# Masked attention and the last expert phase of a transformer kernel run as one pipeline of joint steps

## The chip, the cores and the metric

The kernel runs on one core of a Trainium2 chip. The metric is the device time of one execution in microseconds. Three executions of the kernel before took 1880.29, 1882.85 and 1883.6 us, with a median of 1882.85.

## The reference

The input is x of shape (128, 64, 128), that is 8192 tokens of width 128, with a context of the same shape. Eight sublayers are added to x one after another. Six of them are untouched here. The last two are:

```
q = layernorm(x) @ Wq.T + bq
x = x + softmax(q @ ctx.T / sqrt(128) + mask) @ ctx          # within each batch of 64 tokens
h = layernorm(x)
scores = relu(h @ W1 + b1) @ W2 + b2                          # 16 experts
scores = scores * sigmoid(tanh(h @ Wg1 + bg1) @ Wg2 + bg2)
e = argmax(softmax(scores))
x = x + h * expert_scales[e] + expert_biases[e]
```

Just before them, x also takes in the outputs of the routed expert phase ahead, each row times its share.

## The kernel before

x stays in SBUF for the whole program as 64 tiles of 128 tokens. The work goes by blocks of TB = 4 tiles (512 tokens), so there are NB = 16 blocks. Each sublayer is a phase: a program for each engine, written out by hand, with semaphores between engines and a barrier of all engines after the phase. An engine runs its own instructions strictly in the order written, so the order of the calls in its `step` function sets what waits behind what.

Phase d (`phase_context_attention` with `projects_queries=True`, lines 819 to 1070) is the masked attention. For each block VectorE adds the returned rows of the routed phase (L1522), takes the statistics of the layernorm (L106, L112, L116), normalises (L151), evicts the queries with bias and scale (L1013), takes the negative row maximum of the scores (L1018), inverts the softmax sums (L1024), multiplies the probabilities by the inverses (L1026), and adds the attention's output to x (L1033). GpSimd raises the variance to the power of minus one half (L122). TensorE turns the normalised block (L158), projects queries (L888), adds the mask by a small matmul (L894) and makes the scores (L899), turns the probabilities (L907) and applies them to the context (L916). ScalarE copies turned blocks (L972, L980) and takes the exponentials with their sums (L964). SyncE loads the context, its transpose, the mask and the returned rows, two to four blocks ahead. The score bank is double (`bank_s`). In the steady state a step of VectorE holds the maximum of block s, the returned rows and norm of block s+2, the query of block s+1 and the residual of block s-1.

Phase e (`phase_expert_affine`, lines 1084 to 1277) starts after the barrier. TensorE turns the normalised block (L158), multiplies by W1 and Wg1 side by side (L1127), by W2 and Wg2 (L1133), turns the one-hot of the chosen expert (L1140) and selects the expert's scale and bias by eight matmuls against a table split in a high and a low part (L1146). ScalarE copies the turned blocks (L1165, L1181), applies relu and tanh (L1170, L1171), and the tanh of the gate (L1176). VectorE adds the router's bias and applies the gate (L1206 to L1217), finds the best expert (L1222, L1228, L1232), makes the one-hot in four pieces (L1236), and combines scale, bias and x (L1245, L1251, L1255). It takes the norm's statistics two blocks ahead and normalises one block ahead. The first two norms of phase e are begun in the last steps of phase d (`ahead.begin`, `ahead.follow`). SyncE stores each finished block. The expert banks are double (`bank_e`).

Both phases peel off the first four steps (two for ScalarE in phase e) and the last ones, and run the others in hardware loops (`run_fours`, `run_pairs`, `run_skewed`).

## Time and profile before

| what | value |
|---|---|
| median of 3 executions | 1882.85 us |
| the profiled execution | 1883.13 us |
| its span, first to last instruction | 1881.2 us |
| PE busy (share of the span) | 1441.6 us (77%) |
| DVE busy | 1305.0 us (69%) |
| ACT busy | 794.7 us (42%) |
| POOL busy | 774.9 us (41%) |
| mean granted TensorE clock | 0.829 |

PE is TensorE, PEld its weight loads, DVE VectorE, ACT ScalarE, POOL GpSimd and SP SyncE. A busy share is the part of the span in which an engine executed something.
### The profile page before, as it was taken

The numbers are of one execution on the slowest core, as the hardware profiler recorded it, in microseconds if no ns is written. First come the engines' busy times: TensorE is split into PE (matmuls) and PEld (weight loads), VectorE is DVE, ScalarE is ACT, GpSimd is POOL, SyncE is SP. The second block draws the span as 40 slices with busy tenths as digits, with TensorE's granted clock in tenths as the row PEclk, the third lists the DMA queues.
The fourth block names the chain that finished last, engine by engine and source line by source line (L and its number), as shares of the span: only waits on it lengthen the run. The fifth ranks groups of instructions, "written<-read, shape, count | busy, mean of one in ns | idle before, by whom it ended". The sixth has DMA issues, their size and how long they took to land. (4 is left out here: it accounts for less than half of the span.)

```text
span 1881.2 us, 37259 instructions
## 1 busy us (share of the span) xinstructions
PE 1441.6 (77%) x9237; PEld 1176.4 (63%) x9247; DVE 1305.0 (69%) x4524; ACT 794.7 (42%) x2015; POOL 774.9 (41%) x868
## 2 busy tenths in 40 slices
PE   4999979896999999977955555487444885877886
PEld 3788757775999999975633333376433663554554
DVE  3888777775555555548968887788774554786776
ACT  2777733332344444332337888554231331333222
POOL 1222146675344444331149999311664663111110
PEclk9999989998999999988975666598556997787555
DMA  6111001113211111114400000122211221331000
GB/s 224 40 41 43 12 22 43 42 43 86 68 52 53 51 52 52 48 50 122 130 6 1 0 0 0 34 90 84 85 47 57 73 73 61 102 101 40 24 33 34
DMA packets 95259, 104.33 MB, mean 55 GB/s; under 512 B 12756, under 2 KB 70758, under 8 KB 94280
## 3 DMA queue, kind: packets, MB, share of 16 engines
q1 hardware_dynamic: 78512, 67.66, 12.2%
q0 software_dynamic: 12928, 26.67, 4.3%
q10 hardware_dynamic: 3736, 9.07, 1.3%
q8 instruction: 30, 0.49, 0.1%
q14 instruction: 53, 0.43, 0.1%
HBM read 69.73 MB, written 33.62 MB: 55 GB/s over the span
## 5 line engine op out<-in xcount | busy, mean ns | idle before, releaser
L1945 POOL DMA_INDIRECT routed_back<-i_result,i_dest x140 | 136.2, 973 | 219.0 <-ACT i_result L2042 195.6
L2077 DVE TENSOR_TENSOR norm_rows<-norm_rows,i_bank_u 128x512 f32<-128x512 f32 x140 | 96.2, 687 | 162.7 <-ACT norm_rows L2033 162.7
L1428 POOL DMA_INDIRECT routed_rows_in<-norm_rows,f_row_slot x128 | 126.9, 991 | 66.7 <-issue 66.7
L2007 PE MATMUL i_bank_y<-down_sb,norm_rows 128*128 x1120 | 141.0, 280 | 3.7 <-issue 1.6
L2007 PEld LDWEIGHTS i_bank_y<-down_sb,norm_rows 128*128 128x128 f32 x1120 | 131.8, 194 | 11.2 <-issue 11.2
L2033 ACT ACTIVATE norm_rows<-i_bank_g 128x512 f32<-128x512 f32 x140 | 83.7, 598 | 113.9 <-PE i_bank_u L1996 113.9
L1996 PE MATMUL i_bank_g<-i_x_hi,i_mine 128*128 128x256 f32 x560 | 113.8, 296 | 2.5 <-DVE i_x_lo L2065 2.5
L1996 PE MATMUL i_bank_u<-i_x_hi,i_mine 128*128 128x256 f32 x560 | 107.4, 284 | 0.0
L2072 DVE CAST i_mine<-f_parts 128x2048 fp32r x70 | 85.7, 1225 | 9.5 <-PEq L1572 9.2
L1677 ACT ACTIVATE f_silu<-f_bank_g 128x512 f32<-128x512 f32 x64 | 38.2, 597 | 124.9 <-PE f_bank_u L1614 124.9
L1848 POOL DMA_INDIRECT routed_back<-j_result,j_dest x72 | 70.4, 978 | 46.1 <-issue 21.9
L1996 PEld LDWEIGHTS i_bank_g<-i_x_hi,i_mine 128*128 128x128 f32 x560 | 87.1, 193 | 3.3 <-DVE i_x_lo L2065 3.1
L1996 PEld LDWEIGHTS i_bank_u<-i_x_hi,i_mine 128*128 128x128 f32 x560 | 87.9, 193 | 0.0
L2042 ACT ACTIVATE i_result<-i_bank_y,i_dest 128x128 f32<-128x128 f32 x140 | 43.8, 364 | 102.9 <-PE i_bank_y L2007 102.9
L122 POOL TENSOR_TENSOR a_ln_rstd<-a_ln_var,minus_half 128x4 f32<-128x4 f32 x16 | 16.1, 1007 | 154.9 <-DVE a_ln_var L116 154.9
L1996 PE MATMUL i_bank_g<-i_x_lo,i_mine 128*128 128x256 f32 x280 | 79.7, 284 | 0.0
L1996 PE MATMUL i_bank_u<-i_x_lo,i_mine 128*128 128x256 f32 x280 | 79.5, 284 | 0.0
L2540 PE MATMUL h_bank_h<-h_ident,h_u 128*128 128x128 f16 x256 | 31.4, 299 | 62.3 <-ACT h_u L2595 59.2
L1428 POOL DMA_INDIRECT routed_rows_in<-norm_rows,g_row_slot x64 | 62.3, 973 | 40.0 <-DVE g_row_slot L1418 25.0
L1624 PE MATMUL f_bank_y<-down_sb,f_hid 128*128 128x128 f32 x512 | 71.2, 282 | 7.9 <-DVE f_hid L1760 7.7
L1624 PEld LDWEIGHTS f_bank_y<-down_sb,f_hid 128*128 128x128 f32 x512 | 63.8, 191 | 18.0 <-DVE f_hid L1760 15.4
L122 POOL TENSOR_TENSOR e_ln_rstd<-e_ln_var,minus_half 128x4 f32<-128x4 f32 x16 | 16.1, 1006 | 130.9 <-DVE e_ln_var L116 130.9
(416 smaller groups left out, 4576.6 us busy)
## 6 DMA issues: line engine op xcount, KB each, us to landing
i_rows<-routed_rows_in SPq DMA_DIRECT2D x70, 130.0 KB, 2.2
b_returned_y<-routed_back SPq DMA_DIRECT2D x32, 256.0 KB, 3.5
j_rows<-routed_rows_in SPq DMA_DIRECT2D x72, 64.5 KB
x_sb<-in_x SPq DMA_DIRECT2D x16, 256.0 KB, 2.7
a_ctxT<-in_ctxT SPq DMA_DIRECT2D x16, 256.0 KB, 2.7
b_ctxT<-in_ctxT SPq DMA_DIRECT2D x16, 256.0 KB, 2.8
c_ctxT<-in_ctxT SPq DMA_DIRECT2D x16, 256.0 KB, 2.7
c_ctx<-in_ctx SPq DMA_DIRECT2D x16, 256.0 KB, 2.8
```

The lines of the kernel that those rows point to most:

```text
L122: pool.tensor_tensor(self.rstd[:, :], self.var[:, :], self.res.minus_half[:, 0:TB], ALU.pow)\
L1428: pool.indirect_dma_start(out=self.r.rows_in, out_offset=bass.IndirectOffsetOnAxis(ap=index, axis=0), in_=rows[:, c, p, t, :], in_offset=N ...
L1624: op = pe.matmul(bank_y[:, bass.ts(t, P)], hid[:, c % 2, bass.ts(t, P)], down[:, SH, c, :], start=(c == 0 and t == 0), stop=(c == CH - 1), ...
L1677: act.activation(silu[:, c % 2, :], bank_g[c % 2][:, :], ACT.Silu).then_inc(silu_done, 1)
L1848: pool.indirect_dma_start(out=self.r.back, out_offset=bass.IndirectOffsetOnAxis(ap=self.dest[:, e:e + 1], axis=0), in_=self.result[:, q, : ...
L1945: pool.indirect_dma_start(out=routed.back, out_offset=bass.IndirectOffsetOnAxis(ap=dest[:, q, a, 0:1], axis=0), in_=result[:, q % 2, a, :] ...
L1996: op = pe.matmul(bank[k][:, bass.ts(a, WIDE)], mine[:, p, w, bass.ts(c, P)], x[:, p, :], start=(term == 0), stop=(term == 2))
L2007: op = pe.matmul(bank_y[p][:, bass.ts(a, D)], hid[:, p, c // 2, c % 2, bass.ts(a, P)], down[:, bass.ds(e, 1), c, :].rearrange("p a d -> p ...
L2033: act.activation(silu[:, k, :, :], bank_g[k][:, :].rearrange("p (a n) -> p a n", a=2), ACT.Silu).then_inc(silu_done, 1)
L2042: op = act.activation(result[:, p, a, :], bank_y[p][:, bass.ts(a, D)], ACT.Copy, scale=share[:, q, a, 1:2])
L2072: dve.tensor_copy(mine[:, p, :, :], parts[:, bass.ds(e, 1), :, :].rearrange("p e k n -> p (e k) n")).then_inc(mine_done, 1)
L2077: dve.tensor_tensor(hid[:, p, k, :, :], silu[:, k, :, :], bank_u[k][:, :].rearrange("p (a n) -> p a n", a=2), ALU.mult)\
```

## The change

Phases d and e become one phase, `phase_masked_attention_and_affine`, without a barrier between them. One step s handles several blocks at once: VectorE takes the maximum of block s, adds the returned rows and takes the front statistics of block s+3, adds the residual and takes the back statistics of block s-1, routes block s-3 and combines block s-4. The steps are written out, with no hardware loops: `run_steps` on VectorE and GpSimd from s = -3, on TensorE and ScalarE from -2.

Both norms share their statistics, moments and variance in one set of 2 x TB columns (`JointNorm`): the front norm's block in the first four, the back norm's in the last four. GpSimd computes the power, then the product of mean and rstd and its negative. ScalarE normalises with `Identity`, scale rstd and bias minus mean times rstd, one activation for each tile. The query eviction moves to ScalarE too, with a scaled bias column. The probabilities are not scaled: the residual multiplies the attention's output by the inverse sum and adds x in one instruction for each tile. The one-hot is one instruction for four tiles. In place of double score and expert banks there is one score bank and one pair of expert banks; `bank_q` serves queries and hidden units, and `bank_p` the turned probabilities, the turned back norm and the turned one-hots. The phase ahead of these is unchanged, but for the early norm of e, which is gone.

```diff
-    ln, ahead = (Norm(nc, ph, sem, res), res.early["e"]) if projects_queries else (res.early["c"], res.early["g"])
+    ln, ahead = (Norm(nc, ph, sem, res), None) if projects_queries else (res.early["c"], res.early["g"])
...
+class JointNorm:
...
+    def blocks(self, s):
+        return ([(s + 3, 0)] if s + 3 < NB else []) + ([(s - 1, TB)] if 1 <= s <= NB else [])
+    def columns(self, s):
+        firsts = [first for _, first in self.blocks(s)]
+        return slice(min(firsts), max(firsts) + TB) if firsts else None
+    def statistics(self, dve, s):
+        if not self.blocks(s):
+            return
+        for i, first in self.blocks(s):
+            for t in range(TB):
+                xt = self.res.x[:, bass.ds(i * TB + t, 1), :].rearrange("p a d -> p (a d)")
+                op = dve.bn_stats(self.stats[:, first + t, :], xt)
+        op.then_inc(self.stats_done, 1)
+    def aggregate(self, dve, s):
+        if not self.blocks(s):
+            return
+        dve.wait_ge(self.stats_done, s + 4)
+        after(dve, self.shift_done, s + 3)
+        for _, first in self.blocks(s):
+            for t in range(TB):
+                op = dve.bn_aggr(self.moments[:, first + t, :], self.stats[:, first + t, :])
+        op.then_inc(self.moments_done, 1)
+    def variance(self, dve, s):
+        c = self.columns(s)
+        if c is None:
+            return
+        dve.wait_ge(self.moments_done, s + 4)
+        dve.tensor_scalar(self.var[:, c], self.moments[:, c, 1], EPS, None, ALU.add).then_inc(self.var_done, 1)
+    def power(self, pool, s):
+        c = self.columns(s)
+        pool.wait_ge(self.var_done, s + 4)
+        after(pool, self.front_done, at_most(s + 3))
+        after(pool, self.back_done, s - 1)
+        pool.tensor_tensor(self.rstd[:, c], self.var[:, c], self.res.minus_half[:, c], ALU.pow).then_inc(self.rstd_done, 1)
+        pool.wait_ge(self.rstd_done, s + 4)
+        pool.tensor_tensor(self.shift[:, c], self.moments[:, c, 0], self.rstd[:, c], ALU.mult).then_inc(self.product_done, 1)
+        pool.wait_ge(self.product_done, s + 4)
+        pool.tensor_scalar(self.shift[:, c], self.shift[:, c], -1.0, None, ALU.mult).then_inc(self.shift_done, 1)
+    def powers(self, pool):
+        run_steps(lambda s, q, h: self.power(pool, s), -3, NB + 1)
+    def normalise(self, act, s, i, first, xhat, free_sem, free_count):
+        act.wait_ge(self.shift_done, s + 3)
+        after(act, free_sem, free_count)
+        for t in range(TB):
+            xt = self.res.x[:, bass.ds(i * TB + t, 1), :].rearrange("p a d -> p (a d)")
+            op = act.activation(xhat[:, t, :], xt, ACT.Identity, bias=self.shift[:, first + t:first + t + 1],
+                                scale=self.rstd[:, first + t:first + t + 1])
+        op.then_inc(self.back_done if first else self.front_done, 1)
...
+def phase_masked_attention_and_affine(nc, res, sem):
+    ph = Phase(nc, "d")
+    ln, returned = JointNorm(nc, ph, sem, res), Returned(nc, ph, sem, res, res.routed2)
+    xhat_e = res.norm_rows[:, 0, :, :, 0:D]
+    xhat_d = ph.sb("xhat", [P, TB, D])
...
+    bank_t, bank_q, bank_s, bank_p, bank_o, bank_r, bank_e0, bank_e1 = (ph.ps(f"bank_{n}") for n in ("t", "q", "s", "p", "o", "r", "e0", "e1"))
+    bank_e = [bank_e0, bank_e1]
...
+            def step(s, q, h):
+                if 1 <= s and s + 3 < NB:
+                    returned.load(sp, s + 3, (q + 3) % 4)
+                if s + 2 < NB:
+                    load_transposed(s + 2, q % 2)
+                if s + 1 < NB:
+                    load(s + 1, (q + 1) % 2)
+                if 4 <= s:
+                    store(s - 4, q % 2)
+            returned.load(sp, 0, 0)
+            load_transposed(0, 0)
+            for i in range(1, 4):
+                returned.load(sp, i, i)
+            load_transposed(1, 1)
+            load(0, 0)
+            run_steps(step, 0, NB + 4)
...
+            def queries(i):
                 pe.wait_ge(xT_done, i + 1)
-                after(pe, h_done, i)
-                pe.matmul(bank_h[:, :], res.w_h3[:, :], xT[:, :], start=True, stop=True).then_inc(h_ps, 1)
-            def scores(i):
+                after(pe, h_done, i - 3)
+                pe.matmul(bank_q[:, :], res.w_q3[:, :], xT[:, :], start=True, stop=True).then_inc(q_ps, 1)
...
+            def turn_prob(i):
+                pe.wait_ge(exp_done, i + 1)
+                after(pe, pick_done, i - 2)
...
+            def turn_back(i, q):
+                pe.wait_ge(ln.back_done, i + 1)
+                pe.wait_ge(probT_done, at_most(i + 2))
...
+            def pick(i):
+                pe.wait_ge(onehot_done, i + 1)
+                pe.wait_ge(eT_done, at_most(i + 2))
...
             def step(s, q, h):
-                scores(s)
-                if peeled(s) + 1 < NB:
-                    front(s + 1, (q + 1) % 4)
-                back(s, q % 2)
-            front(0, 0)
+                if 0 <= s + 1 < NB:
+                    queries(s + 1)
+                if 1 <= s <= NB:
+                    turn_prob(s - 1)
+                if 4 <= s:
+                    expert(s - 4)
+                if 1 <= s <= NB:
+                    attend(s - 1, (q + 1) % 2, h * 2 + (q - 1) // 2)
+                if 0 <= s + 1 < NB:
+                    scores(s + 1, (q + 1) % 2, h * 2 + (q + 1) // 2)
+                if 2 <= s < NB + 2:
+                    turn_back(s - 2, (q + 2) % 4)
+                if 0 <= s + 2 < NB:
+                    turn_front(s + 2)
+                if 2 <= s < NB + 2:
+                    hidden(s - 2)
+                if 3 <= s < NB + 3:
+                    pick(s - 3)
+                if 2 <= s < NB + 2:
+                    route(s - 2)
             pe.wait_ge(table_split, 2)
-            run_fours(pe, step, NB)
+            run_steps(step, -2, NB + 4)
...
+            def query(i):
+                act.wait_ge(q_ps, i + 1)
+                after(act, score_ps, i)
+                act.activation(qT[:, :], bank_q[:, :], ACT.Identity, bias=q_bias[:, 0:1], scale=scale).then_inc(q_done, 1)
...
+            def step(s, q, h):
+                if 0 <= s < NB:
+                    exponentials(s)
+                if 3 <= s < NB + 3:
+                    gate(s - 3)
+                if 0 <= s + 1 < NB:
+                    query(s + 1)
+                if 1 <= s <= NB:
+                    turned_prob(s - 1)
+                if 2 <= s < NB + 2:
+                    ln.normalise(act, s, s - 2, TB, xhat_e[:, (q + 2) % 4, :, :], scaled_done, s - 5)
+                if 0 <= s + 2 < NB:
+                    ln.normalise(act, s, s + 2, 0, xhat_d, xT_ps, s + 2)
+                if 2 <= s < NB + 2:
+                    turned_back(s - 2)
+                if 0 <= s + 2 < NB:
+                    turned_front(s + 2)
+                if 2 <= s < NB + 2:
+                    hidden(s - 2)
+                if 3 <= s < NB + 3:
+                    pick(s - 3)
...
+            def inverses(i, p):
+                dve.wait_ge(exp_done, i + 1)
+                after(dve, x_done, i - 1)
+                dve.reciprocal(inv[:, p, :], total[:, :]).then_inc(inv_done, 1)
+            def residual(i, p):
+                dve.wait_ge(out_ps, i + 1)
+                dve.wait_ge(inv_done, i + 1)
+                for t in range(TB):
+                    xt = res.x[:, bass.ds(i * TB + t, 1), :].rearrange("p a d -> p (a d)")
+                    op = dve.scalar_tensor_tensor(out=xt, in0=bank_o[:, bass.ts(t, P)], scalar=inv[:, p, t:t + 1], in1=xt,
+                                                  op0=ALU.mult, op1=ALU.add)
+                op.then_inc(x_done, 1)
...
+            def choose(i):
+                dve.wait_ge(bestf_done, i + 1)
+                after(dve, pick_ps, i)
+                dve.tensor_tensor(onehot[:, :, :], iota, bestf[:, :].unsqueeze(2).to_broadcast([P, TB, E3]), ALU.is_equal)\
+                   .then_inc(onehot_done, 1)
...
             def step(s, q, h):
-                n = peeled(s)
-                if n + 1 < NB:
-                    normalise(s + 1, (q + 1) % 4)
-                score(s)
-                route(s)
-                if n + 2 < NB:
-                    ln.statistics(dve, s + 2)
-                if n >= 1:
-                    combine(s - 1, (q + 3) % 4, h - (q == 0))
-            def normalise(i, q):
-                after(dve, xT_ps, i - 3)
-                ln.normalise(dve, i, q, scaled_done, i - 3)
+                attending, routing, joining = 0 <= s < NB, 3 <= s < NB + 3, 4 <= s
+                if attending:
+                    maximum(s)
+                if routing:
+                    score(s - 3)
+                if s + 3 < NB:
+                    add_returned(s + 3, (q + 3) % 4, h + (q + 3) // 4)
+                if attending:
+                    inverses(s, q % 2)
+                if routing:
+                    gate(s - 3)
+                if joining:
+                    rescale(s - 4, q)
+                if routing:
+                    tops(s - 3)
+                if 1 <= s <= NB:
+                    residual(s - 1, (q + 1) % 2)
+                if routing:
+                    indices(s - 3)
+                if s + 3 < NB:
+                    dve.wait_ge(returned.added, s + 4)
+                if 1 <= s <= NB:
+                    dve.wait_ge(x_done, s)
+                ln.statistics(dve, s)
+                if routing:
+                    first_index(s - 3)
+                ln.aggregate(dve, s)
+                if routing:
+                    choose(s - 3)
+                ln.variance(dve, s)
+                if joining:
+                    add_bias(s - 4)
+                    finish(s - 4, q % 2, h * 2 + q // 2 - 2)
...
+            run_steps(step, -3, NB + 4)
...
-          phase_attention_projected_out, phase_best_expert, phase_attention_masked, phase_expert_affine]
+          phase_attention_projected_out, phase_best_expert, phase_masked_attention_and_affine]
```

## Rows read from the trace of the kernel before

**Rows 1.** Windows over the two phases, all engines (us, PE, PEld, DVE, ACT, POOL, clock, DMA share)
```profile
1583.00:1727.00 144.00, 105.65 (x450) 71.43 (x451) 105.69 (x374) 41.17 (x161) 18.16 (x18) 0.77 0.29 88
1727.00:1881.00 154.00, 119.59 (x416) 77.92 (x414) 110.52 (x603) 42.46 (x81) 14.09 (x14) 0.53 0.08 28
```

**Rows 2.** Waits, phase d
```profile
DVE d_nmax L1018 <- PE d_bank L899: 18.5, 16, 2.3
```

**Rows 3.** Waits, phase e
```profile
DVE e_glog L1206 <- PE e_bank L1133: 22.9, 13, 5.5
```

**Rows 4.** Groups of instructions by line and shape, VectorE, phase d
```profile
L1013 DVE TENSOR_SCALAR d_qT<-d_bank,cols_sb 128x512 f32<-128x512 f32 x16 | 11.9, 744 | 0.0
...
L1026 DVE TENSOR_TENSOR d_prob<-d_prob,d_inv 128x512 f32<-128x512 f32 x16 | 11.1, 694 | 0.6
...
L1522 DVE SCALAR_TENSOR_TENSOR x_sb<-d_returned_y,routed_share,x_sb 128x128 f32<-128x128 f32 x32 | 9.0, 345 | 14.0 <-DMA d_returned_y<-routed_back 14.0
...
L151 DVE TENSOR_SCALAR d_xhat<-x_sb,d_ln_moments,d_ln_rstd 128x128 f32 x32 | 8.9, 343 | 1.4 <-POOL d_ln_rstd L122 1.2
...
L1033 DVE TENSOR_TENSOR x_sb<-x_sb,d_bank 128x512 f32 x8 | 5.4, 677 | 0.0
```

**Rows 5.** The same view, phase e
```profile
L1236 DVE TENSOR_SCALAR e_onehot<-rows_sb,e_bestf 128x16 f32<-128x16 f32 x64 | 10.3, 229 | 0.6
```

**Rows 6.** The same view, whole span: ScalarE scale and bias, GpSimd power
```profile
L2607 ACT ACTIVATE h_u<-h_act_out,h_shift_h,h_moments_h 128x512 f32<-128x512 f32 x64 | 46.9, 803 | 30.8 <-DVE h_shift_h L2704 30.8
...
L209 POOL TENSOR_TENSOR g_ln_rstd<-g_ln_var,minus_half 128x8 f32<-128x8 f32 x8 | 13.3, 1667 | 21.5 <-DVE g_ln_var L193 21.3
```

**Rows 7.** Timeline of one step of phase d (start us, length us, engine, line)
```profile
1640.51 0.69 DVE L1018 TENSOR_REDUCE d_nmax<-d_bank 128x4 f32<-128x512 f32 x1 [1.55 <-PE d_bank L899]
...
1642.14 0.60 ACT L980 ACTIVATE d_probT<-d_bank 128x512 f32<-128x512 f32 x1 [0.18 <-PE d_bank L907]
...
1642.64 0.36 ACT L964 ACTIVATE d_prob<-d_bank,d_nmax 128x128 f32<-128x128 f32 x1
...
1642.98 1.05 PE L916 MATMUL d_bank<-d_ctx,d_probT 128*128 128x128 f32 x8
...
1643.91 0.22 ACT L964 ACTIVATION_READ_ACCUMULATOR d_prob<-d_bank,d_nmax 128x1 f32 x1
...
1643.96 1.12 PE L894 MATMUL d_bank<-d_mask,batch_rows_sb 2*128 2x512 f32 x2
1644.10 1.01 POOL L122 TENSOR_TENSOR d_ln_rstd<-d_ln_var,minus_half 128x4 f32<-128x4 f32 x1 [7.54 <-DVE d_ln_var L116]
...
1644.38 0.69 DVE L1026 TENSOR_TENSOR d_prob<-d_prob,d_inv 128x512 f32<-128x512 f32 x1
...
1646.97 1.16 PE L899 MATMUL d_bank<-d_ctxT,d_qT 128*128 128x128 f32 x8 [1.89 <-DVE d_qT L1013]
...
1647.97 0.60 PE L158 MATMUL d_bank<-ident_sb,d_xhat 128*128 128x128 f32 x4
```

**Rows 8.** Timeline of one step of phase e
```profile
1802.28 0.39 PE L1146 MATMUL e_bank<-e_table_hi,e_pickT 16*128 16x256 f32 x1 [0.68 <-ACT e_pickT L1181]
...
1803.56 1.06 PE L1133 MATMUL e_bank<-w_r_sb,e_hT 128*128 128x17 f32 x8
```

**Rows 9.** Windows in phases c, d and e: the granted clock
```profile
1240.00:1250.00 10.00, 7.66 (x58) 6.59 (x59) 9.19 (x29) 4.89 (x17) 1.54 (x2) 1.00 0.33 107
1655.00:1663.00 8.00, 6.84 (x31) 4.79 (x29) 6.57 (x23) 2.59 (x10) 1.01 (x1) 0.75 0.32 99
1850.00:1859.00 9.00, 7.64 (x28) 5.08 (x27) 7.10 (x39) 2.64 (x5) 1.01 (x1) 0.50 0.07 27
```

**Rows 10.** Timeline, first work of phase d
```profile
1585.68 1.14 DVE L1522 SCALAR_TENSOR_TENSOR x_sb<-d_returned_y,routed_share,x_sb 128x128 f32<-128x128 f32 x4 [13.97 <-DMA d_returned_y<-routed_back]
...
1598.84 0.69 DVE L1018 TENSOR_REDUCE d_nmax<-d_bank 128x4 f32<-128x512 f32 x1 [2.25 <-PE d_bank L899]
```

**Rows 11.** Timeline, tail of phase e
```profile
1868.71 0.22 DVE L1206 TENSOR_SCALAR e_glog<-e_bank,rows_sb 128x4 f32<-128x4 f32 x1 [3.74 <-PE e_bank L1133]
```

More of the change, by code:

```diff
@@ new lines, in turn_prob, with attend @@
+            def turn_prob(i):
+                pe.wait_ge(exp_done, i + 1)
+                after(pe, pick_done, i - 2)
+                for t in range(TB):
+                    op = pe.transpose(bank_p[:, bass.ts(t, P)], prob[:, t, :], res.ident[:, :])
+                op.then_inc(probT_ps, 1)
+            def attend(i, p, half):
+                pe.wait_ge(probT_done, i + 1)
+                pe.wait_ge(ctx_in[p], 16 * (half + 1))
+                after(pe, x_done, i)
+                for t in range(TB):
+                    op = pe.matmul(bank_o[:, bass.ts(t, P)], probT[:, bass.ts(t, P)], ctx[:, p, t, :], start=True, stop=True)
+                op.then_inc(out_ps, 1)
@@ new lines, in turn_back, with hidden @@
+            def turn_back(i, q):
+                pe.wait_ge(ln.back_done, i + 1)
+                pe.wait_ge(probT_done, at_most(i + 2))
+                for t in range(TB):
+                    op = pe.transpose(bank_p[:, bass.ts(t, P)], xhat_e[:, q, t, :], res.ident[:, :])
+                op.then_inc(eT_ps, 1)
+            def hidden(i):
+                pe.wait_ge(eT_done, i + 1)
+                pe.wait_ge(q_done, at_most(i + 4))
+                pe.matmul(bank_q[:, :], res.w_h3[:, :], eT[:, :], start=True, stop=True).then_inc(h_ps, 1)
@@ L1160, in _, with exponentials, gate @@
         @block.scalar
         def _(act):
-            def turned(i):
+            def exponentials(i):
+                act.wait_ge(nmax_done, i + 1)
+                after(act, probT_ps, i)
+                after(act, inv_done, i)
+                for t in range(TB):
+                    op = act.activation(prob[:, t, :], bank_s[:, bass.ts(t, P)], ACT.Exp, bias=nmax[:, t:t + 1], accum_out=total[:, t:t + 1])
+                op.then_inc(exp_done, 1)
+            def gate(i):
+                act.wait_ge(glog_done, i + 1)
+                after(act, sgate_done, i)
+                act.activation(thg[:, :], glog[:, :], ACT.Tanh, scale=0.5).then_inc(thg_done, 1)
@@ L1178, in pick @@
-            def pick(s):
-                act.wait_ge(pick_ps, s + 1)
-                after(act, expert_ps, s)
-                act.activation(pickT[:, :], bank_p[0:E3, :], ACT.Copy).then_inc(pick_done, 1)
-            def step(s, p, h):
-                gate(s)
-                if peeled(s) + 1 < NB:
-                    turned(s + 1)
-                pick(s)
-                if peeled(s) + 1 < NB:
-                    hidden(s + 1)
+                act.activation(hT[0:RH3, :], bank_q[0:RH3, :], ACT.Relu, bias=res.cols[0:RH3, 10:11]).then_inc(relu_done, 1)
@@ new lines, in maximum, with add_returned @@
+            def maximum(i):
+                dve.wait_ge(score_ps, i + 1)
+                after(dve, exp_done, i)
+                dve.tensor_reduce(nmax[:, :], bank_s[:, :].rearrange("p (t k) -> p t k", t=TB), AX_X, ALU.max, negate=True).then_inc(nmax_done, 1)
+            def add_returned(i, q, quarter):
+                dve.wait_ge(returned.loaded[q], 16 * (quarter + 1))
+                for t in range(TB):
+                    xt = res.x[:, bass.ds(i * TB + t, 1), :].rearrange("p a d -> p (a d)")
+                    op = dve.scalar_tensor_tensor(out=xt, in0=returned.y[:, q, 0, t, :], scalar=res.routed2.share[:, bass.ds(i * TB + t, 1)],
+                                                  in1=xt, op0=ALU.mult, op1=ALU.add)
+                op.then_inc(returned.added, 1)
@@ L1254, in combine, with finish @@
-                after(dve, stored[p], 16 * (h * 2 + q // 2))
-                dve.tensor_tensor(result[:, p, :, :], scaled[:, :, :], res.x[:, tiles(s), :], ALU.add).then_inc(result_done, 1)
+            def finish(i, p, half):
+                dve.wait_ge(biased_done, i + 1)
+                after(dve, stored[p], 16 * half)
+                dve.tensor_tensor(result[:, p, :, :], scaled[:, :, :], res.x[:, tiles(i), :], ALU.add).then_inc(result_done, 1)
             def step(s, q, h):
-                n = peeled(s)
```

187 lines of the change are left out of this document (106 added, 81 removed).

## The prediction

> **What bounds the kernel now.** I read, in this order, the page, the windows over the last two phases, their waits, their groups of instructions by line, and the timeline of single steps. Phase d (masked attention) and phase e (routing and affine) run from 1583 to the end at 1881 us, some 298 us [rows 1]. In neither is an engine full: VectorE is busy 105.7 of 144 us and 110.5 of 154 us. The reader is to see in the waits what fills the rest. In d VectorE waits 18.5 us for TensorE's scores before the maximum [rows 2], while TensorE waits for VectorE's query (1.89 us ahead of L899 in the one step shown [rows 7]). In e VectorE waits 22.9 us for the router scores [rows 3]. Each phase is one short ring between the engines, and the stretches in which one block waits cannot be used by another phase's block. TensorE's granted clock averages 0.77 in d and 0.53 in e [rows 1], so most of its 119.6 busy us in e are spent at the 1.2 GHz level.
>
> **VectorE's work, in busy time over 16 blocks.** Removed: four groups like L151 (both norms, two groups each), 4 x 8.9 = 35.6; the query eviction 11.9; the scaling of the probabilities 11.1; the residual as two groups of 5.4 = 10.8 [rows 4]; the one-hot in four pieces 10.3 [rows 5]. Together 79.7. Added: the residual as four scalar_tensor_tensors, priced as L1522, two groups of 9.0 = 18.0 [rows 4] (its first input is in PSUM; L1033 reads PSUM too and costs 677 ns against 694 for L1026 from SBUF, so I add nothing; bounds 14 and 22); the one-hot in one instruction, at most 16 x 0.229 = 3.7. So 105.7 + 110.5 - 79.7 + 21.7 = 158.2, or 9.9 us a block. That is the floor of a joint step.
>
> **ScalarE.** It gains eight 128x128 activations a step with scale and bias from SBUF. No row has the shape. At 128x512 both pointers cost 0.80 [rows 6] against 0.60 with none (L980) [rows 7]; an exponential at 128x128 with one pointer is 0.36 long, so two make 0.46, and L980 to L964 starts 0.50 apart for a length of 0.60, an overlap of 0.10: 0.37 each, 3.0 for eight (bounds 0.25 and 0.46 each: 2.0 to 3.7). Query 0.60 (half way between 0.60 and 0.80, less the overlap), exponentials 1.37 (1642.64 to the last accumulator at 1643.91 and 0.1), four copies 2.0, two hidden activations 1.2, the gate 0.2. Sum 8.4 a step: under VectorE's 9.9, but its order matters below.
>
> **GpSimd.** The power of 8 columns is 1.67 [rows 6], and two small instructions follow it. Their form has no row: from 0.1 each to a power's 1.67 each, so 1.9 to 5.0 together; I take 2.3, as the work is a few columns. They start near a step's end and are wanted by ScalarE some 3.4 us into the next: 2.5 us of slack, so nothing in the steady state, up to 0.2 at the upper bound. On the first block they stand on the path: 0.6.
>
> A rule speaks against the three. The Trainium skill (SBUF — State Buffer, the section on the shared port pair) says that a GpSimd operation and a VectorE operation with two SBUF inputs block one another for a whole instruction. In this trace they do not visibly: L1026, with two SBUF inputs, starts at 1644.38 inside GpSimd's 1644.10 to 1645.11 and takes 0.69 [rows 7], against 0.694 on average [rows 4]. By the rule the step would grow by up to 2.3; by the row by nothing, and I go by the row.
>
> **TensorE at full clock**, start to start where a row allows it [rows 7, 8], else length less 0.15 of overlap: four turns 4 x 0.45 = 1.8 (L158); two projections and the mask 3 x 0.97 = 2.9 (L894); scores 1.0 (1646.97 to 1647.97); attend 0.98 (1642.98 to 1643.96); experts 1.0 (within 1802.28 to 1803.56); router 0.9 (L1133, 1.06). Sum 8.6 a step.
>
> **The step as a whole.** I set M, the maximum of block s, at 0. Nmax is done at 0.69; ScalarE's exponentials start at 0.73, with gate and query behind them it copies the turned probabilities at 2.8 to 3.4. TensorE has by then done queries, turn_prob and expert, and attends 3.46 to 4.6. VectorE would reach the residual at 0.69 + two short router operations 0.4 + 1.1 (add_returned) + a wait of 0.2 for the exponentials + 0.6 (inverse, gate) + 0.75 + 0.4 = 4.1 to 4.4, so it waits 0.3. Behind the residual stand both statistics, the index operations, add_bias and finish: 9.9 less the 3.9 ahead of it, or 6.0. So M to M is 4.65 + 6.0 = 10.65. Meanwhile TensorE after attend: mask and scores 1.97, two turns 0.9, a wait of 0.4 for the copy of eT, hidden 0.97, pick 0.45 (its one-hot comes at about 9.1), a wait of 1.1 for the two hidden activations, router 0.9. With queries, turn_prob and expert its own ring is 8.6 + 1.5 = 10.1. I take 10.7: VectorE 93% busy.
>
> Queued behind the new waits: on TensorE, pick waits for choose and the router and next step's queries stand behind it; the router result is needed 0.7 into the next step, about when it comes. On SP, load(s+1) waits for attend and store(s-4) for finish; ahead of each is a step of slack against landings that the page has at 2 to 3 us. The scale, bias and mask DMAs stay as many. Straight code in place of loops: 0, bound 10 us over 23 steps if each stalled by 0.4; the first four steps of e are straight now and look like the rest.
>
> **Fill and drain.** Phase d's first VectorE work stays at 1585.68 and its first maximum at 1598.84 becomes 1600.0 [rows 10]: 0.6 on GpSimd and 0.5 for a norm on ScalarE. Steps 0, 1 and 2 are ruled by TensorE before its clock has risen and by ScalarE: queries, mask, scores and a turn, 3.4 x 2 + 0.6 = 7.4; then 8.3; then 10.0 as block 0's routing front queues on ScalarE. Step 3 starts at 1625.7. Thirteen steps (3 to 15) of 10.7 end at 1764.8. Step 16 has no new block: TensorE 5.2 of the 8.6, in part at the lower clock, 8.5. Step 17 is routing alone, 7.5 (a step of e now is about 9, less norm and statistics). From the last score operation to the end it is now 1868.71 to 1881.2, 12.5 [rows 11]; block 14's rescale stands within it, 12.9. End: 1764.8 + 8.5 + 7.5 + 12.9 = 1793.7, which saves 87.5 of 1881.2. The profiled execution took 1883.13 for its span of 1881.2, so 1.9 lie around it: 1795.6, say 1796. The median of the runs is 1882.85, within 0.3 of that execution, so no correction.
>
> **Where the gain comes from**: 298 us for 32 block visits become 208 for 16 joint ones. 58 us of VectorE work go; the 18.5 and 22.9 of waits shrink to about 13; one drain, barrier and fill go.
>
> **Clock.** The sum assumes the 2.4 GHz level in steps 3 to 15. For it: a stretch of phase c with VectorE 92% and TensorE 77% busy is granted 1.00 [rows 9]; the joint step has TensorE at 8.6 of 10.7, 80%. Against it: d falls to 0.75 in a stretch, and e stays at 0.50 with TensorE busy 7.64 of 9 us [rows 9], so a busy look at the low level does not lift it.
>
> **Rivals.**
> A. VectorE hides every wait: 9.9 a step. Thirteen steps of 0.8 less: 1786. For it: VectorE is 92% busy in c with the same kind of ring. Against: residual must wait for attend, which hangs on M by 4.6.
> B. The handoffs add up. ScalarE's norms at 3.7 rather than 3.0 push turned_back, hidden and the router back, and the router result then holds VectorE at each step's start: 11.7 a step, 13 more: 1809. For it: seven of ScalarE's jobs now stand in one fixed order. Against: 8.4 of 10.7 us.
> C. The clock wavers as in d: mean 0.8. TensorE's ring is 8.6/0.8 + 1.5 = 12.2; 13 x 1.5 = 20, 2 more in steps 16 and 17: 1818. The Trainium skill (TensorE: Matmul & The Clock Gate, A second HAM failure mode: psum-queue depth-cycling) says that short idles between groups of matmuls can swing the clock between its levels; the waits of 0.4 and 1.1 above are such idles. The rows of c speak against it.
> D. The other side: the clock stays at 1.2 GHz throughout, as in e. The ring is 17.2 + 0.6 = 17.8, since slower turns cover most waits. 13 x 7.1 = 92 in steps 3 to 15, 12 in steps 1 and 2, 3 in step 16: 1903, slower by 20. It decides from 16.5 a step (5.8 more over 15 steps is the whole gain), a mean clock of about 0.55. For it: e. Against: d's matmuls are in the same step and rise by themselves, and at this level TensorE would be 97% busy.
> E. The change is not what it says: a wait across steps ties the joint steps to a full block's latency, some 18 us; as slow as D by another way. No wait I read does this.
>
> **From this to the numbers.** Chances: forecast 0.45 (own range 1788 to 1806), A 0.15, B 0.17, C 0.17, D and E together 0.04, and 0.02 for no change. Range 1774 to 1828: it takes in A with the cheaper residual and activations (12 us), and C with the ends of its costs. A measurement here tells 0.2% from no change. Faster 0.94, same 0.02, slower 0.04.
>
> **What would show it.** M to M (starts of the maximum) 10.7 us in the middle; VectorE's busy time from the phase's start to the end near 158 us; the wait ahead of the residual for attend 0.3 a step and a small one ahead of the inverse; norm activations 0.37 apart; granted clock above 0.95 in steps 3 to 15; first maximum near 1600, last result near 1790. Wrong if the clock is under 0.9, if VectorE waits over 1.5 us a step, or if the first step that has all parts starts after 1632.

## The result and the profile after

The changed kernel takes 1858.62 us (median of 4, 1857.0 to 1860.64) against 1881.82 before (median of 4, one run more than the 1882.85 above rests on): a ratio of 0.9875, with a 95% interval of 0.9859 to 0.989. It is faster by 1.25%, 23 us, where I had forecast 1796 and a range down from 1828. The direction was right; three quarters of the gain did not come.

The page of the changed kernel has the busy time by engine (share of the span, instructions). VectorE had 1305.0 us before and ScalarE 794.7.

```profile
PE 1425.4 (77%) x9246; PEld 1168.5 (63%) x9247; DVE 1237.2 (67%) x4353; ACT 853.7 (46%) x2159; POOL 779.9 (42%) x896
```

VectorE has lost 67.8 us (I had worked out 58) and ScalarE has gained 59. So the work has gone as the change says. It is time between the work that has not.

The tile view of the negative maxima (count, min/median/max ns, first and last start) and four windows of the changed kernel (stretch, us, busy time of PE, PEld, DVE, ACT, POOL with instructions, granted clock, DMA share, GB/s) give its pace. The second and third window are one step each, from maximum to maximum:

```profile
L1418 DVE TENSOR_REDUCE d_nmax<-d_bank_s x16: 681/684/692, 1597.8 to 1807.5; 128x4 f32<-128x512 f32 x16
```

```profile
1640.00:1740.00 100.00, 83.05 (x364) 57.27 (x365) 60.08 (x338) 57.12 (x152) 14.74 (x21) 0.78 0.23 72
...
1643.88:1661.60 17.72, 15.02 (x62) 10.50 (x60) 8.95 (x52) 9.43 (x25) 3.32 (x4) 0.69 0.11 31
...
1705.75:1719.27 13.52, 10.82 (x55) 7.70 (x54) 9.03 (x51) 8.86 (x24) 2.10 (x4) 0.87 0.25 80
...
1830.00:1840.00 10.00, 8.60 (x28) 5.41 (x27) 6.08 (x35) 4.29 (x9) 1.50 (x3) 0.50 0.07 27
```

The first maximum starts at 1597.85 and the last at 1807.5. The one of block 3, the first step with all parts, starts at 1626.91, against the 1625.7 of the forecast. That sum held by luck: the first maximum came 2.2 us earlier than forecast, and the three steps behind it took 5.2, 10.6 and 13.3 us where 7.4, 8.3 and 10.0 had been priced. From there twelve steps take 180.6 us, 15.05 each instead of 10.7, which is 52 of the 62 us by which the span missed. They are not alike: they last from 13.5 us, at a clock of 0.87, to 17.7, at 0.69. From the last maximum to the last router result it is 35.8 us instead of 26.7, with the clock at 0.50 in the window shown; that is 9 more. The last stretch, from the last router result to the end, takes 12.7 (forecast 12.9). In the middle VectorE is busy 60 of 100 us and TensorE's clock is 0.78, where the forecast had 93% and 1.00.

The waits of the joint phase (who waited for whom: us in total, times, longest) answer [rows 2, 3]:

```profile
DVE d_glog L1445 <- PE d_bank_r L1293: 52.0, 16, 5.3
...
DVE d_inv L1431 <- ACT d_prob L1344: 29.6, 16, 4.3
PE d_bank_o L1274 <- ACT d_probT L1355: 27.5, 15, 2.8
ACT d_prob L1344 <- issue: 26.2, 13, 3.3
DVE x_sb L1438 <- PE d_bank_o L1274: 22.0, 16, 3.0
DVE d_nmax L1418 <- PE d_bank_s L1258: 6.8, 4, 5.6
...
ACT d_prob L1344 <- PE d_bank_p L1266: 4.8, 2, 3.1
...
DVE x_sb L1424 <- DMA d_returned_y<-routed_back: 3.3, 5, 1.9
```

VectorE's wait for the scores has shrunk from 18.5 us to 6.8, of which 5.6 are a single one, but its wait for the router result has more than doubled, from 22.9 [rows 3] to 52.0, and waits for the exponentials (29.6) and for attend (22.0) have come. ScalarE stands 26.2 us ahead of the exponentials. The view calls that "issue": it names no releaser for it. In two more steps it names TensorE's turn of the probabilities (L1266), 4.8 us. The timeline of one step shows what the other thirteen wait for (start, length, engine, line):

```profile
1700.31 1.12 DVE L1438 SCALAR_TENSOR_TENSOR x_sb<-d_bank_o,d_inv,x_sb 128x128 f32<-128x128 f32 x4 [0.88 <-PE d_bank_o L1274]
...
1705.75 0.68 DVE L1418 TENSOR_REDUCE d_nmax<-d_bank_s 128x4 f32<-128x512 f32 x1
...
1707.36 0.59 ACT L1381 ACTIVATE d_pickT<-d_bank_p 16x512 fp32r<-16x512 f32 x1
...
1707.38 1.07 PE L1293 MATMUL d_bank_r<-w_r_sb,d_hT 128*128 128x17 f32 x8 [1.04 <-ACT d_hT L1376]
...
1708.30 1.10 PE L1250 MATMUL d_bank_q<-d_xT,w_q_sb 128*128 128x512 f32 x2
...
1709.24 0.60 PE L1266 MATMUL d_bank_p<-ident_sb,d_prob 128*128 128x128 f32 x4
...
1709.93 0.37 ACT L1344 ACTIVATE d_prob<-d_bank_s,d_nmax 128x128 f32<-128x128 f32 x1 [1.99 <-issue]
...
1711.40 0.70 ACT L1360 ACTIVATE d_qT<-d_bank_q,d_q_bias 128x512 f32<-128x512 f32 x1
...
1711.97 0.61 ACT L1355 ACTIVATE d_probT<-d_bank_p 128x512 f32<-128x512 f32 x1
...
1712.64 1.16 PE L1274 MATMUL d_bank_o<-d_ctx,d_probT 128*128 128x128 f32 x8 [1.66 <-ACT d_probT L1355]
...
1713.84 1.13 DVE L1438 SCALAR_TENSOR_TENSOR x_sb<-d_bank_o,d_inv,x_sb 128x128 f32<-128x128 f32 x4 [0.63 <-PE d_bank_o L1274]
```

The maximum L1418 is done at 1706.43 and ScalarE is free from 1707.95. The exponentials of the block start at 1709.93. From 1707.38 on TensorE does the router (L1293), the queries (L1250) and the turn of the last block's probabilities (L1266), which ends at 1709.84. The exponentials wait for that turn, because they overwrite the one probability buffer that it reads: the line `after(act, probT_ps, i)` in `exponentials`. Behind the exponentials on ScalarE stand the gate, the query eviction (L1360) and only then the copy of the turned probabilities (L1355), for which attend (L1274) waits 1.66 us. And attend, the scores, the turns, the hidden units and the router follow on TensorE, in one order. So the ring is router, queries, turn, exponentials, query eviction, copy, attend, and round to the router: VectorE is not in it.

### The profile page after: what moved, and what is told of

Its sections match the earlier page's. It is cut to its first block and busy times, and to the rows that moved or that the text cites. A ratio compares the mean times of both kernels' runs of the same rounds, so it can differ in the third digit from the quotient of the medians.

```text
span 1856.0 us, 36693 instructions
## 1 busy us (share of the span) xinstructions
PE 1425.4 (77%) x9246; PEld 1168.5 (63%) x9247; DVE 1237.2 (67%) x4353; ACT 853.7 (46%) x2159; POOL 779.9 (42%) x896
## 5 line engine op out<-in xcount | busy, mean ns | idle before, releaser
L1149 POOL TENSOR_TENSOR d_ln_rstd<-d_ln_var,minus_half 128x8 f32<-128x8 f32 (+1 forms) x20 | 28.3, 1416 | 219.6 <-DVE d_ln_var L1141 208.0
```

## The experiments

My theory R was this ring. The rival C was that the low clock alone made the loss, since TensorE's work takes over a quarter longer at 0.78. A third, L, arose from the traces: the returned rows. In the diffs below `...` stands for code left out, and where a step's order changes, its calls are listed without their conditions.

### Two probability buffers

```diff
-    ... ph.sb("prob", [P, TB, P]), ...
+    ... ph.sb("prob", [P, 2, TB, P]), ...
...
-                    op = pe.transpose(bank_p[:, bass.ts(t, P)], prob[:, t, :], res.ident[:, :])
+                    op = pe.transpose(bank_p[:, bass.ts(t, P)], prob[:, i % 2, t, :], res.ident[:, :])
...
-                after(act, probT_ps, i)
+                after(act, probT_ps, i - 1)
...
-                    op = act.activation(prob[:, t, :], ...)
+                    op = act.activation(prob[:, i % 2, t, :], ...)
```

> A second buffer for the probabilities in the joint phase; all orders as in the changed kernel. Theory R (ring through the single probability buffer): in the changed kernel the exponentials of block s cannot start before TensorE has turned block s-1, which stands behind router and queries; ScalarE idles 1.99 us there in the step at 1709.93. With two buffers they start right after ScalarE's last copy, some 1.7 us earlier a step: the mean distance of two maxima falls from 13.98 to about 12.2 and the time from 1858.6 to about 1832. Theory C (the low clock alone is the loss): the wait only moves elsewhere, distance 13.5 or more, time 1850 or more.

Measured: 1814.82 us, ratio to before 0.9655 (0.9631 to 0.9679). That is 44 us off the changed kernel where R asked for 26, and C is out as the only cause. ScalarE's 26.2 us ahead of the exponentials are gone from the waits. The window shows why the gain is more: the clock rises too, without any work added.

```profile
1640.00:1740.00 100.00, 87.92 (x482) 61.40 (x482) 75.95 (x433) 77.71 (x214) 17.42 (x27) 0.95 0.28 88
...
DVE x_sb L1424 <- DMA d_returned_y<-routed_back: 19.7, 9, 3.8
```

### The same buffer, another order

```diff
 TensorE step
-  queries(s + 1); turn_prob(s - 1); ...
+  turn_prob(s - 1); queries(s + 1); ...
 ScalarE step
-  exponentials(s); gate(s - 3); query(s + 1); turned_prob(s - 1); ...
+  turned_prob(s - 1); exponentials(s); gate(s - 3); query(s + 1); ...
```

> Still one probability buffer. Only the written order changes: TensorE turns the probabilities ahead of the queries, and ScalarE copies the turned probabilities ahead of the exponentials of the next block. Theory R: the turn leaves the ring's way by 0.95 us and the copy no longer waits behind exponentials, gate and query, so attend starts up to 2.6 us earlier: distance of maxima about 11.9, time about 1830. Theory C: as for the second buffer, 1850 or more, as no work is removed.

Measured: 1808.05 us, 0.9608 (0.9586 to 0.9629). Two exchanges in the written order, no buffer, no work removed, and 50 us gone, 2.7% of the program; R had given 1830, so it was 22 us short here too. Window, waits and timeline of this kernel:

```profile
1640.00:1740.00 100.00, 87.39 (x452) 58.83 (x450) 74.60 (x431) 75.88 (x202) 16.89 (x24) 0.90 0.28 88
...
DVE x_sb L1424 <- DMA d_returned_y<-routed_back: 15.6, 8, 3.0
```

```profile
1696.23 1.07 PE L1293 MATMUL d_bank_r<-w_r_sb,d_hT 128*128 128x17 f32 x8 [0.93 <-ACT d_hT L1376]
...
1697.14 0.63 PE L1266 MATMUL d_bank_p<-ident_sb,d_prob 128*128 128x128 f32 x4
...
1697.82 0.60 ACT L1355 ACTIVATE d_probT<-d_bank_p 128x512 f32<-128x512 f32 x1 [1.03 <-PE d_bank_p L1266]
1698.44 0.37 ACT L1344 ACTIVATE d_prob<-d_bank_s,d_nmax 128x128 f32<-128x128 f32 x1
...
1699.70 1.16 PE L1274 MATMUL d_bank_o<-d_ctx,d_probT 128*128 128x128 f32 x8
```

The turn now follows the router at once, and the copy ends at 1698.42, 2.2 us after the router's start at 1696.23. In the changed kernel the copy ended at 1712.58, 5.2 us after the router's start. ScalarE's exponentials run while TensorE selects the experts. A new wait appears in both kernels: VectorE for the returned rows (L1424), 19.7 and 15.6 us, where the changed kernel has 3.3.

### Only TensorE's exchange

Only the first half of the edit above.

> The changed kernel with one edit: TensorE turns the probabilities ahead of the queries; ScalarE's order is as in the changed kernel, so the copy still stands behind the exponentials. Theory R: the ring shortens by the 0.95 us of the queries, and the denser TensorE is granted a little more clock: 1830 to 1842, about half of the gain of e3_copy_first. Rival (what counted in e3_copy_first was ScalarE's copy alone): 1850 or more.

Measured: 1827.89 us, 0.9706 (0.9662 to 0.9751). 31 of the 50 us come with a turn that no longer stands behind 0.95 us of queries, and the rival, ScalarE's copy alone, is out. That is 2 us a step, so it is not the 0.95 alone; the clock in the window is 0.83 against 0.78.

```profile
1640.00:1740.00 100.00, 86.17 (x413) 57.86 (x412) 67.56 (x381) 67.59 (x187) 14.77 (x21) 0.83 0.25 77
```

### Filler for the clock

```diff
             def attend(i, p, half):
+                after(pe, x_done, i)
+                for k in range(2):
+                    pe.matmul(bank_o[:, 0:384], res.ident[:, :], res.w_a[:, 0:3, :], start=True, stop=True)
                 pe.wait_ge(probT_done, i + 1)
                 pe.wait_ge(ctx_in[p], 16 * (half + 1))
-                after(pe, x_done, i)
```

> The changed kernel plus two idle matmuls a step (384 columns, into the bank that attend overwrites) placed where TensorE waits ahead of attend; their results are thrown away. Theory C: the filled wait raises the granted clock in the joint phase from about 0.76 to 0.95 or more, and the distance of maxima falls from 13.98 to about 12.2, time about 1830. Theory R: the ring with its waits stands whatever the clock; the clock part is worth some 1.5 us a step at most and the fillers cost up to 1 us where they run slow, so time 1840 to 1865.

Measured: 1828.13 us, 0.9709 (0.9687 to 0.9732). The number is the one that C gave, and the miss is R's: I had priced the clock too low.

```profile
1640.00:1740.00 100.00, 88.05 (x472) 57.37 (x471) 71.21 (x404) 71.73 (x197) 16.88 (x24) 1.00 0.27 83
...
L1420 DVE TENSOR_REDUCE d_nmax<-d_bank_s x16: 681/684/692, 1603.3 to 1781.8; 128x4 f32<-128x512 f32 x16
...
ACT d_prob L1346 <- issue: 27.6, 13, 4.6
```

With useless work in the wait the clock is 1.00 and each of the middle steps takes 12.3 us, while ScalarE still stands 27.6 us ahead of the exponentials. This splits the 15.05: 12.3 is the ring at full clock, 1.6 over the forecast's 10.7; the other 2.7 is the clock. Over twelve steps that makes 19 and 33 us, so the clock is the larger part. The changed kernel's own steps fit this: 13.5 us at 0.87, 17.7 at 0.69. The kernel with two buffers, in its full steps at a clock of 1.00, takes 11.2 to 11.8 us, 0.5 to 1.0 less than this one: of the 41 us by which its twelve steps are shorter, some 10 are then the ring and some 30 the clock (an estimate from these steps). The two are not independent: where the ring was shortened and nothing added, the clock rose by itself (0.95, 0.90 and 0.83 in the three windows above). That it falls because the ring's waits thin out TensorE's work is my reading, and not shown; the next run does not bear it out.

### A buffer and an order together

TensorE: turn_prob, expert, queries, attend, turn_back, scores, hidden, pick, turn_front, route. ScalarE: exponentials, gate, turned_prob, normalise back, query, turned_back, normalise front, hidden, pick, turned_front. Two probability buffers.

> Second probability buffer and a new order: TensorE turn of probabilities, experts, queries, attend, turn of the back norm, scores, hidden, pick, turn of the front norm, router; ScalarE exponentials, gate, copy of probabilities, back norm, query, copy, front norm, copy of hidden, pick, copy. Theory R: TensorE's waits inside the step nearly go, the distance comes to 10.0 to 11.0, and the denser TensorE is granted over 0.9 of its clock: time about 1812, down from 1858.6. Theory C: the clock stays at about 0.75 in the joint phase and the time above 1840.

Measured: 1815.53 us, 0.9664 (0.9634 to 0.9694), no better than the buffer alone (0.9655 in the same runs). The time is near the 1812 of R, but by luck: the middle steps take 11.4 to 13.7 us and not 10 to 11, and the clock did not come to 0.9:

```profile
1640.00:1740.00 100.00, 90.24 (x439) 63.82 (x438) 70.70 (x400) 71.17 (x193) 16.85 (x24) 0.81 0.27 85
```

TensorE is busier here than in the buffer's kernel (in part because it is slower), and is still granted less. What let the clock fall in this order I have not settled. VectorE waits 18.4 us for the returned rows here, as in the others, and the next runs took that up.

### The load of the returned rows

```diff
 SyncE step
-  returned.load(s + 3); load_transposed(s + 2); load(s + 1); store(s - 4)
+  load_transposed(s + 2); load(s + 1); returned.load(s + 4); store(s - 4)
```

In the order of e3_copy_first:

> The order of e3_copy_first, and on SyncE the load of the returned rows of block s+4 is issued in step s ahead of the store of block s-4, in place of block s+3's load at the start of step s behind the store of block s-5. Theory L (the load stands behind a store that waits for the end of VectorE's step, and VectorE then waits for its landing: 15.6 us in 8 steps of e3_copy_first): that wait goes, and with it most of its length; 1808 becomes about 1798. Rival (VectorE would wait for the router scores or the exponentials instead, as these come late too): 1804 to 1808.

Measured: 1802.98 us, 0.9594 (0.9574 to 0.9613), against 0.9608 (0.9586 to 0.9629) without the edit; the intervals overlap, so the time, which lies between the 1798 of L and the 1804 of its rival, does not tell the two apart. Of the wait for the rows one of 1.9 us is left, in the fill, and VectorE's wait for the exponentials has grown from 14.7 to 22.7 us: mostly the rival.

```profile
DVE d_inv L1431 <- ACT d_prob L1344: 22.7, 16, 2.3
DVE d_glog L1445 <- PE d_bank_r L1293: 21.7, 15, 4.4
```

The same edit in the changed kernel's own order:

> The changed kernel with only the load of the returned rows moved one step ahead of the store. In the changed kernel VectorE waits 3.3 us in all for these rows and 52.0 us for the router scores just before, so theory R says that the load is hidden there: 1855 to 1861, no change. Rival (the load holds the changed kernel too): 1845 or less.

Measured: 1860.85 us, 0.9902 (0.9872 to 0.9932): no change against 1858.62, as R said. The load is hidden behind the router result as long as the ring is slow.

### The query eviction back on VectorE

```diff
 ScalarE step
-  exponentials(s); gate(s - 3); query(s + 1); turned_prob(s - 1); ...
+  exponentials(s); gate(s - 3); turned_prob(s - 1); ...
 VectorE step
+  query(s + 1)   (tensor_scalar, add and multiply, as before the change)
   inverses(s)
```

> The changed kernel with one part undone: the queries are evicted by VectorE again, between the returned rows and the inverses, where it waits in the changed kernel. Theory R: the eviction stood between exponentials and the copy of the turned probabilities on ScalarE, in the ring, so the ring shortens by 0.6 us a step and the time falls from 1858.6 to about 1845. Rival (ScalarE's order does not matter, the ring is TensorE's): 1855 to 1862.

Measured: 1849.6 us, 0.9842 (0.9821 to 0.9862), against 0.9875 (0.9859 to 0.989) for the changed kernel. The medians differ by 9 us in R's direction, between R's 1845 and the rival's 1855, and the intervals just touch. In this order the move of the eviction to ScalarE most likely cost time: what it freed on VectorE was worth nothing there, as VectorE had time to spare.

### Orders for VectorE's floor

With the early load, one probability buffer, and the orders that the expectation names:

> One probability buffer, early load, and new orders on TensorE (turn of probabilities, experts, attend, queries, turn of the back norm, scores, hidden, turn of the front norm, pick, router), ScalarE (gate, copy of probabilities, back norm, exponentials, query, copy, front norm, hidden, pick, copy) and VectorE (router scores, maximum, gate, tops, indices, one-hot, returned rows, residual, inverses, rescale, statistics and the rest). Theory R: the waits that are left (one-hot ahead of pick, hidden units ahead of the router) shrink; distance of maxima about 10.3 and time 1785 to 1798. Rival: the ring is now VectorE's own work and its waits for landings, so no gain over e6_early_load, 1798 to 1808.

Measured: 1788.46 us, 0.9534 (0.9492 to 0.9576), as R said.

```profile
1640.00:1740.00 100.00, 92.69 (x532) 65.61 (x531) 89.17 (x484) 86.00 (x237) 20.42 (x30) 0.95 0.31 96
...
L1418 DVE TENSOR_REDUCE d_nmax<-d_bank_s x16: 679/680/693, 1597.2 to 1745.6; 128x4 f32<-128x512 f32 x16
```

```profile
1692.61 1.07 PE L1293 MATMUL d_bank_r<-w_r_sb,d_hT 128*128 128x17 f32 x8 [0.61 <-ACT d_hT L1376]
...
1693.52 0.64 PE L1266 MATMUL d_bank_p<-ident_sb,d_prob 128*128 128x128 f32 x4
1693.71 0.22 DVE L1445 TENSOR_SCALAR d_glog<-d_bank_r,rows_sb 128x4 f32<-128x4 f32 x1 [0.24 <-PE d_bank_r L1293]
...
1693.98 0.68 DVE L1418 TENSOR_REDUCE d_nmax<-d_bank_s 128x4 f32<-128x512 f32 x1
...
1694.19 0.60 ACT L1355 ACTIVATE d_probT<-d_bank_p 128x512 f32<-128x512 f32 x1
...
1695.22 1.16 PE L1274 MATMUL d_bank_o<-d_ctx,d_probT 128*128 128x128 f32 x8
...
1696.23 0.35 ACT L1344 ACTIVATE d_prob<-d_bank_s,d_nmax 128x128 f32<-128x128 f32 x1
```

After the third distance of maxima, nine of twelve are 9.8 us and three are 11.1 to 11.2; VectorE is busy 89 of 100 us. The exponentials start 2.6 us after the router's end, and VectorE waits for them only 3.1 us in the whole phase (29.6 in the changed kernel), since the copy and attend go ahead of them. What is left is 23.8 us of wait for the router result. Windows on the single steps show what the longer ones are: the granted clock is 0.85 in each of the three and 1.00 in the nine others. In the one from 1673.07 to 1684.21 VectorE waits 1.62 us for the router result, in the one before 0.24.

Three runs around this one:

> As e6_early_load, plus one idle matmul of 384 columns a step ahead of the router, where TensorE waits for the hidden units; its result is thrown away. If the clock (0.87 in the middle of e3_copy_first) still costs, it rises to 0.95 or more and the time falls by 3 to 8 us against e6_early_load; if it costs nothing at this density, the time is the same or up to 5 us longer.

Measured: 1795.58 us, 0.9545 (0.951 to 0.958). This is e6_early_load with one idle matmul a step ahead of the router, 7 us faster in the same runs, but the intervals just overlap (0.9574 and 0.958), and the clock of the stretch from 1620 to 1750 went only from 0.96 to 0.97. Not settled.

> e8_new_order plus one idle matmul of 384 columns a step ahead of the router, thrown away. The middle steps are VectorE's 9.8 us at a clock of 0.95, so the clock has nothing left to give there: 1785 to 1792, as without it. Rival (the slower steps of 11.2 us are clock drops, which the filler removes): 1780 to 1785.

Measured: 1785.96 us, 0.9511 (0.9477 to 0.9546), as without the filler. Two steps of 11.2 among ten of 9.8 are still there (three of twelve before), again at a clock of 0.85. So the rival was right that they are drops of the clock, but the filler does not cure them: the first comes after a step in which TensorE was busy 9.60 of 9.77 us.

> Second probability buffer, early load and an order made for it: TensorE turn of probabilities, queries, attend, turn of the back norm, experts, hidden, pick, scores, turn of the front norm, router; ScalarE gate, copy, back norm, query, copy, exponentials, front norm, hidden, pick, copy; VectorE router scores, maximum, gate, tops, returned rows, indices, residual, one-hot, rescale, inverses, statistics and the rest. With e8_new_order at 9.8 us a step, which is VectorE's own work, theory R expects no more from a buffer: 1784 to 1792. Rival (a buffer still hides waits in fill and drain): 1780 or less.

Measured: 1782.86 us, 0.9484 (0.9453 to 0.9514), the lowest time of the study, 4.1% under the changed kernel (its interval still overlaps that of e8_new_order).

```profile
1640.00:1740.00 100.00, 95.26 (x574) 66.51 (x574) 93.80 (x513) 93.23 (x257) 22.19 (x33) 1.00 0.35 104
```

Eleven of its distances of maxima from the fourth on are 9.4 or 9.5 us, none is 11, VectorE is busy 94 of 100 us, and its wait for the router result is 7.4 us in the whole phase. The time lies between R's 1784 and the rival's 1780. What R rested on was wrong: 9.8 us was not VectorE's own work, which is 9.2 to 9.3 us a step busy. Which part of the gain is the buffer's and which the order's stays open. So VectorE's floor was nearly reached, and it lies a little below the 9.9 of the forecast; TensorE, busy 95 of 100 us at a clock of 1.00, has hardly more room.

## Why the prediction was wrong

Two steps failed, the wait and the clock; together they are the 52 us of the twelve middle steps.

**The wait.** The step that failed is in "The step as a whole": "Nmax is done at 0.69; ScalarE's exponentials start at 0.73". They start 4.18 us after the maximum's start in the step shown. I had taken the exponentials to wait for the maximum alone. The wait for the turn of the last block is in the code, and stood in the kernel before too, where TensorE turned the probabilities just after the scores. In the joint step that turn stands behind queries, and these behind the router. The forecast had TensorE's "own ring" at 10.1 us and VectorE's path at 10.65 side by side; the wait ties the exponentials, gate, query and copy into TensorE's ring. That is 12.3 at full clock, measured with the filler: 1.6 a step, 19 us. It is rival E's mechanism ("a wait across steps"), to which, with D, I had given 0.04 and the sentence "No wait I read does this"; it was one such wait, at a smaller price.

**The clock.** The step that failed is "The sum assumes the 2.4 GHz level in steps 3 to 15". It cost 2.7 us a step, 33 us, the larger part. The forecast took 1.00 from a stretch of phase c [rows 9] at 77% busy, and the changed kernel has 0.78 at 83% busy. Rival C had the number 0.8 and the price of 1.5 us a step; the price measured is 2.7. C had let VectorE's path hide part of it; TensorE's 8.6 us of work take 2.7 longer at the 0.76 granted from 1620 to 1800 (an estimate), and in the longer ring nothing hides them. Rival C alone gives 1818 and not 1858.6. That 10.7 + 1.6 + 2.7 is 15.0 proves nothing, as the two terms are what is left over. The condition under which I took c's row, a TensorE with 8.6 of work in 10.7, was not met in the changed kernel, as a step of 15 has 57%; in the two kernels whose steps came to 9.8 and 9.4 us the clock is 0.95 and 1.00.

**SyncE.** "Ahead of each is a step of slack" was wrong for the returned rows: the load of block s+3 stands behind the store of block s-5, which waits for the end of VectorE's step, and is wanted 1 us into the next. It cost 3.3 us in the changed kernel and nothing in time, and 15 to 20 us of waits in four of the kernels with shorter steps.

**Held.** VectorE's removed and added work, roughly: 67.8 saved against 58, and 147.4 us busy from 1583 on against the 158.2 of the forecast, so 9.2 a block and not 9.9. The residual from PSUM costs 345 ns an instruction, the same as L1522 from SBUF [rows 4]. ScalarE's norms start 0.385 us apart (four from 1712.45 to 1713.99) against 0.37; the group view has them at 0.50 long:

```profile
L1438 DVE SCALAR_TENSOR_TENSOR x_sb<-d_bank_o,d_inv,x_sb 128x128 f32<-128x128 f32 x64 | 18.0, 345 | 22.0 <-PE d_bank_o L1274 22.0
...
L1165 ACT ACTIVATE d_xhat<-x_sb,d_ln_shift,d_ln_rstd 128x128 f32<-128x128 f32 x64 | 26.4, 497 | 6.9 <-POOL d_ln_shift L1153 6.9
```

The tail held (12.7 against 12.9), and the start of step 3 by luck (1626.91 against 1625.7).

**The drain.** Steps 16 and 17 had been priced at 8.5 and 7.5, the first "in part at the lower clock". From router result to router result they took 11.9 and 8.5, with the clock at 0.50 from 1820 to 1840; the rest of the 9 us is in step 15.

**The rival on the other side**, a clock at the low level throughout, did not come.

## What to carry to other kernels

When two pipelines are joined, follow every wait for a buffer to be free, and not only the waits for data, through the new written order of the engine that frees it: each single buffer between two engines ties their orders into one ring, and the ring's length is the step. Before adding a buffer, try to exchange two calls: putting the freeing operation first in the step and the copy that others wait for ahead of the long job was worth 50 us here, the second buffer 44. Both gains hold what the clock gave back with them. And price the clock after the ring is known: here the long ring and the low clock came together, and a shorter ring brought most of the clock back, but not in every order.

## What the runs showed of the hardware

TensorE's granted clock does not follow its busy share alone. In windows of the same 100 us the changed kernel has 83.1 us busy at 0.78 and the kernel with the filler 88.1 at 1.00, while 10 us of phase c before the change had 77% busy at 1.00 [rows 9]. The busy time of the slow stretch is inflated by the slowness itself: in the changed kernel TensorE is busy 10.8 us in the step at 0.87 and 15.0 in the one at 0.69, for the same calls. Idle matmuls in a wait paid for themselves by 30 us, once, in the kernel whose ring left room for them; in the two kernels with a short ring they gave 7 us with touching intervals, and nothing that can be told. What lets the clock fall stays open: in the order of e4_both it is 0.78 over the long stretch from 1620 to 1800, and in e12_order_filler it falls to 0.85 right after a step with TensorE busy 9.60 of 9.77 us.

The row of L1500 shows again what I weighed against the Trainium skill (SBUF — State Buffer, Who interferes with whom): in the changed kernel this VectorE operation with two SBUF inputs runs inside GpSimd's power (1704.54 to 1706.21), which reads SBUF, and takes its usual time, 0.69 us against 0.692 on average. By the rule one of them would wait for the other; for this pair the measurement decides.

```profile
1704.54 1.67 POOL L1149 TENSOR_TENSOR d_ln_rstd<-d_ln_var,minus_half 128x8 f32<-128x8 f32 x1 [11.26 <-DVE d_ln_var L1141]
...
1705.14 0.69 DVE L1500 TENSOR_TENSOR d_result<-d_scaled,x_sb 128x512 f32<-128x512 f32 x1
```
